# Layer 1: one lane of two banks, and a new order of work on TensorE

### What is the reference?

```python
# per batch: lat, ctx are 128 x 512; 16 heads of 32
kv_in = concat([ctx, lat])                       # 256 x 512
q = lat @ q_w + q_b
k, v = split((kv_in @ kv_w + kv_b))              # per head, 256 x 32 each
p = softmax(where(valid, q @ k.T / 32, -inf))    # per head, 128 x 256; latents' keys are always valid
out = (p @ v) @ out_w + out_b + lat
n = out * rsqrt(mean(out * out) + 1e-6) * postnorm_w
y = gelu(n @ mlp_w1 + b1) @ mlp_w2 + b2 + lat    # 512 -> 2048 -> 512
```

### Which lines change?

Queries, keys, values, hidden blocks and turned latents now share one lane of two banks, 5 and 6, in a fixed order of ten uses a batch (`Lane`, `slot`); the scores have banks 0 to 3 for themselves. A use of the lane waits until the use two before it was read. TensorE's order in `batch` is new: the attention product comes right after the queries, the projection between the two halves of the keys, the turned normed rows between the two halves of the values, and the next batch's turned latents before the last quarter of the second MLP product. The scores wait for the copy of the keys and no longer for that of the values. ScalarE's copies follow that order, and in batch 0 scores and values are interleaved. The helpers of ScalarE take their bank from the lane as those of TensorE do.

```diff
+class Lane:
+
+
+
+    def __init__(self, ready, free, banks, first, per_loop):
+        self.ready, self.free, self.banks, self.first, self.per_loop = ready, free, banks, first, per_loop
+
+    def use(self, i, n):
+
+        at = n if i is None else self.first + n
+        before = n if i is None else self.first + (i - 1) * self.per_loop + n
+        return Slot(self.banks[at % len(self.banks)], before + 1, before + 1 + len(self.banks))
+
+
+class Slot:
+
+
+
+    def __init__(self, bank, made, read):
+        self.bank, self.claim, self.made, self.read = bank, made, made, read
...
-        rings = dict(s=([0, 1, 2, 3], NG), a=([2, 3], 6), o=([4], 2), h=([5, 6], NF // 4), m=([7], 2))
-        S = {k: (sem(f"l1_{k}_psum_ready"), sem(f"l1_{k}_psum_free")) for k in rings}
+        rings = dict(s=([0, 1, 2, 3], NG), o=([4], 2), m=([7], 2))
+        S = {k: (sem(f"l1_{k}_psum_ready"), sem(f"l1_{k}_psum_free")) for k in (*rings, "a")}
+        FRONT = ["latents", "q", "k0", "k1", "v0", "v1", "next_latents"]
+        LOOP = ["q", "k0", "k1", "v0", "v1", "h0", "h1", "h2", "h3", "next_latents"]
+        A = Lane(*S["a"], [5, 6], len(FRONT), len(LOOP))
+
+        def slot(i, name):
+
+            if isinstance(i, int) and i == 0:
+                return A.use(None, FRONT.index(name))
+            if isinstance(i, int) and i == B:
+                return A.use(B, LOOP.index(name) - LOOP.index("h0") - 1)
+            return A.use(i, LOOP.index(name))
+
+        def latents_slot(i):
+
+            if isinstance(i, int) and i == 0:
+                return slot(0, "latents")
+            return slot(i - 1, "next_latents")
...
                 def turn_latents(i):
-                    AL.begin(i)
-                    b = AL.next()
-                    pe.wait_ge(AL.free, AL.count)
-                    if not isinstance(i, int) or i > 0:
-                        pe.wait_ge(SR.free, SR.read(i - 1, NG))
+                    ps = claim(latents_slot(i))
                     pe.wait_ge(s_lat, i + 1)
                     for c in range(NC):
-                        mm = nc.tensor.transpose(PS[b][:, c * P:(c + 1) * P], lat[:, c * P:(c + 1) * P], ident[:, :])
-                    mm.then_inc(AL.ready, 1)
+                        mm = nc.tensor.transpose(ps[:, c * P:(c + 1) * P], lat[:, c * P:(c + 1) * P], ident[:, :])
+                    mm.then_inc(A.ready, 1)
...
                def scores(i, half):
...
-                        pe.wait_ge(A.free, A.read(i, 6))
+                        pe.wait_ge(A.free, slot(i, "k1").read)
...
                def mlp_out(i, j):
...
-                    pe.wait_ge(H.free, H.read(i, j + 1))
+                    pe.wait_ge(A.free, slot(i + 1, f"h{j}").read)
...
-                def mlp(i):
-                    for j in range(1, 4):
-                        hidden(i, j)
-                    for j in range(4):
-                        mlp_out(i, j)
-
                 def batch(i, last=False):
                     queries(i)
-                    keys(i)
                     attend(i - 1)
+                    keys(i, 0)
                     project(i - 1)
-                    values(i)
+                    keys(i, 1)
+                    values(i, 0)
                     turn_normed(i - 1)
+                    values(i, 1)
                     scores(i, 0)
                     hidden(i - 1, 0)
                     scores(i, 1)
-                    mlp(i - 1)
+                    for j in range(1, 4):
+                        hidden(i - 1, j)
+                    for j in range(3):
+                        mlp_out(i - 1, j)
                     if not last:
                         turn_latents(i + 1)
+                    mlp_out(i - 1, 3)
 
                 turn_latents(0)
                 queries(0)
-                keys(0)
-                values(0)
+                keys(0, 0)
+                keys(0, 1)
                 scores(0, 0)
+                values(0, 0)
                 scores(0, 1)
+                values(0, 1)
                 turn_latents(1)
                 with pe.Fori(1, B - 1) as i:
                     batch(i)
@@ -788,13 +819,14 @@
                 attend(B - 1)
                 project(B - 1)
                 turn_normed(B - 1)
-                hidden(B - 1, 0)
-                mlp(B - 1)
+                for j in range(4):
+                    hidden(B - 1, j)
+                for j in range(4):
+                    mlp_out(B - 1, j)
...
                def batch_norm(i, first=False):
...
-                        act.wait_ge(A.free, A.read(i - 1, 1))
...
                 def batch(i, last=False):
                     copy_q(i)
-                    copy_k(i)
+                    copy_k(i, 0)
                     squares(i - 1)
-                    copy_v(i)
+                    copy_k(i, 1)
+                    for n in range(NK):
+                        copy_v(i, n)
                     if not last:
                         batch_norm(i + 1)
                     for g in range(4):
@@ -888,10 +910,14 @@
                 batch_norm(0, True)
                 copy_latents(0)
                 copy_q(0)
-                copy_k(0)
-                copy_v(0)
+                copy_k(0, 0)
+                copy_k(0, 1)
                 batch_norm(1)
-                for g in range(NG):
+                for g in range(4):
+                    exps(0, g)
+                for n in range(NK):
+                    copy_v(0, n)
+                for g in range(4, NG):
                     exps(0, g)
                 copy_latents(1)
                 with act.Fori(1, B - 1) as i:
```

More of the change, by code:

```diff
@@ L530, in _ @@
             def _(sp):
-                A = ring("a")
                 def load_x(i):
@@ L566, in loads @@
                     sp.wait_ge(s_negm, i)
-                    sp.wait_ge(A.free, A.read(i - 1, 6))
+                    sp.wait_ge(A.free, slot(i - 1, "v1").read)
                     load_ctx(i)
@@ L636, in _ @@
                     pe.sem_inc(S[k][1], len(rings[k][0]))
-                SR, A, O, H, M = (ring(k) for k in "saohm")
-                AL = ring("a")
-                def turn_latents(i):
-                    AL.begin(i)
-                    b = AL.next()
-                    pe.wait_ge(AL.free, AL.count)
-                    if not isinstance(i, int) or i > 0:
-                        pe.wait_ge(SR.free, SR.read(i - 1, NG))
+                pe.sem_inc(A.free, len(A.banks))
+                SR, O, M = (ring(k) for k in "som")
@@ L646, in turn_latents, with claim @@
+                def claim(u):
+                    pe.wait_ge(A.free, u.claim)
+                    return PS[u.bank]
+                def turn_latents(i):
+                    ps = claim(latents_slot(i))
                     pe.wait_ge(s_lat, i + 1)
                     for c in range(NC):
-                        mm = nc.tensor.transpose(PS[b][:, c * P:(c + 1) * P], lat[:, c * P:(c + 1) * P], ident[:, :])
-                    mm.then_inc(AL.ready, 1)
+                        mm = nc.tensor.transpose(ps[:, c * P:(c + 1) * P], lat[:, c * P:(c + 1) * P], ident[:, :])
+                    mm.then_inc(A.ready, 1)
@@ L651, in queries @@
                 def queries(i):
[L652 to L656, removed]
+                    ps = claim(slot(i, "q"))
+                    pe.wait_ge(A.free, latents_slot(i).read)
                     for m in range(NC):
                         for c in range(NC):
-                            mm = nc.tensor.matmul(PS[b][:, m * P:(m + 1) * P], q_w[:, c, m * P:(m + 1) * P],
+                            mm = nc.tensor.matmul(ps[:, m * P:(m + 1) * P], q_w[:, c, m * P:(m + 1) * P],
@@ L660, in queries @@
                                                   hT[:, c, P:2 * P], start=(c == 0), stop=(c == NC - 1))
                     mm.then_inc(A.ready, 1)
[L663 to L678, removed]
-                        for c in range(NC):
-                            mm = nc.tensor.matmul(PS[b][:, :], hT[:, c, n * P:(n + 1) * P], v_w[:, c, :],
-                                                  start=(c == 0), stop=(c == NC - 1))
-                        mm.then_inc(A.ready, 1)
+                def keys(i, half):
+                    if half == 0:
+                        pe.wait_ge(s_ctx, 16 * i + 16)
+                    ps = claim(slot(i, f"k{half}"))
+                    for e in range(2):
+                        m = 2 * half + e
+                        for c in range(NC):
+                            mm = nc.tensor.matmul(ps[:, e * 256:(e + 1) * 256], k_w[:, c, m * P:(m + 1) * P],
+                                                  hT[:, c, :], start=(c == 0), stop=(c == NC - 1))
+                    mm.then_inc(A.ready, 1)
@@ L684, in scores, with values @@
+                def values(i, n):
+                    ps = claim(slot(i, f"v{n}"))
+                    for c in range(NC):
+                        mm = nc.tensor.matmul(ps[:, :], hT[:, c, n * P:(n + 1) * P], v_w[:, c, :],
```

(42 more changed lines are left out.)

### What did one profiled run look like?

The page is one execution under the profiler, slowest core; times in us unless marked ns, Lnnn a source line. Parts: engine busy times, 40 slices in busy tenths (PEclk is TensorE's granted clock), DMA queues, the critical chain, the costliest instruction groups (busy, mean ns, idle before and its releaser), DMA issues. The chain is left out here.

```text
span 2369.4 us, 56637 instructions
## 1 busy us (share of the span) xinstructions
PE 2177.4 (92%) x22208; PEld 1581.3 (67%) x22208; DVE 1132.9 (48%) x3132; ACT 1166.2 (49%) x3500; POOL 567.6 (24%) x573
## 2 busy tenths in 40 slices
PE   7886799999999999999668999999999999999986
PEld 3443566666666666666456777777877777777754
DVE  4663333333333333333054556556666555666643
ACT  4553344444444444444023556556665655566554
POOL 0001000000000000000044444433444433344420
PEclk9998899999999999999878999999999999999988
DMA  4531222222222222221331101111101011110100
GB/s 161 174 103 60 53 57 56 56 56 56 56 56 56 55 54 54 56 56 42 107 117 21 22 21 22 26 22 26 21 21 26 16 26 22 26 22 17 23 19 10
DMA packets 157658, 115.51 MB, mean 49 GB/s; under 512 B 87328, under 2 KB 132768, under 8 KB 155168
## 3 DMA queue, kind: packets, MB, share of 16 engines
q1 hardware_dynamic: 147200, 81.94, 13.6%
q10 hardware_dynamic: 8032, 18.35, 2.2%
q0 software_dynamic: 2240, 12.58, 1.6%
HBM read 62.49 MB, written 12.58 MB: 32 GB/s over the span
## 5 line engine op out<-in xcount | busy, mean ns | idle before, releaser
L744 PE MATMUL bank<-normedT,mlp_w 128*128 128x128 f32 x2048 | 242.5, 278 | 18.3 <-ACT geluT L849 17.6
L744 PEld LDWEIGHTS bank<-normedT,mlp_w 128*128 128x128 f32 x2048 | 233.8, 193 | 31.4 <-ACT geluT L849 20.4
L754 PE MATMUL bank<-mlp_w,geluT 128*128 128x512 f32 x512 | 222.4, 592 | 0.0
L1970 ACT ACTIVATE scores<-scores,nmax 128x128 f32<-128x128 f32 x512 | 198.3, 396 | 2.5 <-DVE nmax L2232 2.5
L1458 POOL TENSOR_TENSOR k_even_odd<-k_even_odd,decay_products 128x512 f32<-128x512 f32 x80 | 98.3, 1228 | 327.1 <-PE quad L1654 251.5
L754 PEld LDWEIGHTS bank<-mlp_w,geluT 128*128 128x128 f32 x512 | 96.1, 190 | 114.8 <-issue 114.8
L857 ACT ACTIVATE probs<-probs,nmax 128x256 f32<-128x256 f32 x256 | 126.7, 496 | 26.3 <-DVE nmax L923 25.9
L1386 POOL TENSOR_TENSOR gn_rstd<-gn_var_eps,halfs 128x32 f32<-128x32 f32 x16 | 87.0, 5436 | 170.1 <-DVE gn_var_eps L2155 170.1
L2232 DVE CUSTOM_DVE_ANT_0 scores<-quad,mask 128x128 f32<-128x128 f32 x512 | 110.9, 286 | 32.0 <-PE quad L1773 32.0
L2120 DVE TENSOR_TENSOR rT<-rT,decay_products 128x256 f32<-128x256 f32 x96 | 40.9, 426 | 175.7 <-PE quad L1654 71.7
L923 DVE CUSTOM_DVE_ANT_0 probs<-quad,neg_mask 128x256 f32<-128x256 f32 x256 | 90.8, 420 | 71.1 <-PE quad L697 71.1
(11 more groups left out here) (241 smaller groups left out, 4604.0 us busy)
## 6 DMA issues: line engine op xcount, KB each, us to landing
probsT<-probs_turned_blocks SPq DMA_DIRECT2D x512, 64.0 KB, 2.0
x_in<-in_x SPq DMA_DIRECT2D x32, 256.0 KB, 2.8
mlp_w<-in_mlp_w POOLq DMA_DIRECT2D x8, 1024.0 KB, 5.6
ctx_in<-in_ctx SPq DMA_DIRECT2D x16, 256.0 KB, 2.9
l_out<-wy ACTq DMA_DIRECT2D x16, 256.0 KB, 2.2
wy_in<-l_out SPq DMA_DIRECT2D x16, 256.0 KB, 2.7
hT<-in_ctxT SPq DMA_DIRECT2D x16, 256.0 KB, 3.5
l_out<-l_x ACTq DMA_DIRECT2D x16, 256.0 KB, 2.3
```

The source lines that it names most:

```text
L744: mm = nc.tensor.matmul(PS[b][:, f * P:(f + 1) * P], mlp_w1[:, c, m * P:(m + 1) * P], nT[:, c, :], start=(c == 0), stop=(c == NC - 1))
L754: mm = nc.tensor.matmul(PS[M.bank][:, :], gT[:, f, :], mlp_w2[:, f, :], start=(f == 0), stop=(f == NF - 1))
L1970: ac = nc.scalar.activation(s, s, ACT.Exp, bias=nmax[:, k, 2 * c + e:2 * c + e + 1], scale=-1.0, accum_out=rsum[:, kv, gr:gr + 1])
```

### How long did it take before?

| what | before |
|---|---|
| measured time, median of 3 | 2371.73 us |
| the profiled execution's own time | 2371.22 us |
| its span in the profile | 2369.4 us |
| TensorE busy over the span | 2177.4 us (92%) |
| 320 to 1060 us (13 batches of layer 1): TensorE / ScalarE / VectorE busy, of 740 us | 698.35 / 340.17 / 263.41 us |
| granted TensorE clock in that stretch | 1.00 |
| granted TensorE clock from 200 to 320 us (first batches) | 0.84 |
| one batch of the loop, from one GELU wait to the same one 14 batches on ((1110.49 - 295.63) / 14) | 58.2 us |
| keys of a batch / values / turned latents on TensorE | 7.07 / 7.03 / 0.60 us |
| second MLP product of a batch (four quarters) | 13.90 us |
| wait of the first attention product for its second half of probabilities | 11.42 us |

### What did the forecast say?

TensorE was taken to set layer 1's pace, idle only in four short waits a batch. Terms: 29.7 us off for removed waits, 3 us on, first batches about even; 27 us less expected, predicted 2345 us, range 2336 to 2356.

### Did it help?

New time over old: 0.9877, so faster.

The changed kernel takes 2342.26 us (median, 2341.15 to 2343.98) against 2371.06 us for the kernel before: a ratio of 0.9877, 95% interval 0.986 to 0.9894, or 28.8 us less. The profiled execution took 2343.98 us, with a span of 2342.2 us against 2369.4 us before.

A forecast was written before the change was run, and what follows sets the result against it.

The forecast's parts named there:

- The three removed waits: TensorE's layer 1 loop: waits for turned latents (0.69 us), attention eviction (0.96) and value copy (0.44) go, 2.09 us a batch.
- The new wait for moved probabilities: Attention product's second half: wanted at 37.4 us, data at 37.5 us after first scores; wait of 0.1 to 0.3 us.
- The wait for GELU: Fourth hidden block in each layer 1 batch: its wait of 1.17 us stays, with two banks before and after.
- The first batches: Start of layer 1: scores about 6 us earlier, keys behind the long wait (7 us); about even, perhaps 3 us either way.
- The way to the other side: Loop: moves 3 us later, attention products wait 3.3 us against 2.1 saved, 7 lost at start; about 2393 us.

### Why was the prediction right?

**The main cause.** TensorE set layer 1's pace and stood idle in four places of each batch, waiting for another engine's copy of something that it had just made. Two of these waits (for the turned latents and for the attention eviction) got other matrix work of TensorE's own to cover them, and the third went because the scores stopped waiting for the value copy: in a run with the values in one piece again, that wait dropped and the keys ahead of the attention product, values and turned normed rows took 7.39 us, against 7.40 in the changed kernel. The fourth, for GELU, stayed. That took the period from 58.20 to 56.34 us, 26.2 us in 14 periods, of 28.8 us measured. With the new lane of two banks alone, and the old orders and waits, the kernel took 2370.48 us beside 2370.36 us for the kernel before; the banks by themselves made nothing faster. Whether the new orders would have run as well with the old banks was not tried.

**The three removed waits were named rightly; their sizes were too small.** The prediction took them from the rows of idle time: 0.69, 0.96 and 0.44 us, 2.09 in all. Measured from start to start, the turned latents' slot shrank by 0.86 us and that of values and turned normed rows by 0.50 us. The attention product with the projection shrank from 6.43 us to 1.89 + 3.43 = 5.32 us where nothing was waited for (1.89 us is the product in the kernel with the turned latents moved back), 1.11 us. That is 2.47 us.

**The new wait for moved probabilities was foreseen, and it too was too small.** The forecast put the attention product at 36.4 us after the first scores and its second half's data at 37.5 us, hence 0.1 to 0.3 us. The product began 36.0 us after them (617.13 to 653.17 us): the forecast had added the instructions' durations (0.6 and 3.8 us) to the 32.0 us read in the last batch, where from start to start they take 0.43 and 3.66 us. In a batch in the middle the second half started 1.34 us after the first where half of the product takes 1.89 / 2 = 0.95 us; the waits in the profile were 0.26, 0.41 and once 0.95 us. The gross saving less the shortening of the period, 2.47 - 1.87, puts the mean cost at 0.6 us. The run that moved the turned latents back shows the link: it lost only 0.39 us a batch although its latents' slot grew by 0.86 us, because the wait for the moved probabilities went away. The two sizes were off by 0.4 us each, in opposite directions, and the net, 1.9 us a batch by the forecast and 1.87 us measured, came out that near partly by luck.

**The wait for GELU stayed,** as said: 1.17 us before, 1.20 us after.

**The first batches were called about even, within 3 us; they gave 2.6 us.** The forecast had 6 us gained by earlier scores and 7 us lost by the keys, now behind the first attention product's wait of 11.5 us instead of in it. Counted from the queries of batch 0, that product's second half began after 51.3 us instead of 58.1 us, a gain of 6.9 us; from there to the next scores it took 21.5 us instead of 17.3 us, a loss of only 4.2 us, because this stretch also lost the waits for the eviction and the value copy (1.4 us) and had a granted clock of 0.87 instead of 0.74. With keys and attention product exchanged back (and the values in one piece) the first batches took 82.9 us against 87.3 us, and the period was 56.78 us. So the early attention product is worth 14 x 0.44 = 6.2 us in the loop and gives some 4 of them back at the start. At the end of layer 1, which the forecast left out, the profiled execution lost 1.5 us.

**The way to the other side did not come.** It needed moves 3 us later than in the last batch. From scores to data it is 37.4 us in the changed kernel's last batch and was 37.5 us before, and in the middle the second half started 37.4 us after the scores of its batch (617.13 to 654.51 us). The loads in the queue cost nothing that shows. The time forecast for that way, 2393 us, doesn't follow from its own terms: 2371.7 + 14 x (3.3 - 2.1) + 7 = 2395.5 us.

### What carries over to other kernels?

When an engine that sets the pace waits for a copy of its own last product, put independent work of its own between the two, and check that each wait is for something that is read; here one of three was not. Separating the banks of scores and projections did not help while the order left nothing to run. Before moving a consumer forward, work out when its other inputs are ready: here 7 us of slack were spent and 0.3 to 0.6 us a batch of new wait came back. And list every maker that a piece of filler covers before moving it: one half of the keys covered the attention eviction and the other helped to cover the normed rows, and with both moved away a wait of 0.53 us (0.7 us from start to start) arose that was in nobody's list.

### What did the runs show of the hardware?

A short wait on TensorE costs more than its idle row. A row of 0.69 us lengthened the slot by 0.86 us, one of 0.96 us by 1.11 us, one of 0.44 us by 0.50 us, and a row of 0.26 us made the attention product 0.46 us longer (2.35 against 1.89 us): 0.06 to 0.20 us more. Part of it lies in how a row is counted, from the end that the profile gives the instruction ahead: the four turns of the latents are shown with 0.60 us, and without a wait the next instruction starts 0.43 us after the first of them, 0.17 us ahead of that end. The weight loads show another part: without a wait the first one for the queries started 0.43 us ahead of their first matmul (649.08 and 649.51 us in the changed kernel), after the wait at the same time with it (663.57 and 663.58 us in the kernel before). No run isolates what each is worth. The Trainium skill, "TensorE: Matmul & The Clock Gate", section "Single matmul latency", gives a constant of about 166 ns at the high clock for one bf16 matmul on its own beside its columns' time. By that figure, as an estimate, a stream that stops and starts once loses about 0.17 us; these matmuls are float32, and the slots are near it in three of four cases, which doesn't prove that cause. The Trainium skill, "Perfetto Trace Analysis", section "Per-engine timelines", says that the end of a matmul in a profile is estimated. The difference between rows and slots here is in line with it, so the steps are measured from start to start.

The clock after idle time differed between executions of the same or nearly the same code. In the last stretch of layer 1, with waits of 4.4 and 4.3 us in it, the granted clock was 0.85 before (1127.99 to 1162.13 us) and 0.76 after (1099.49 to 1135.15 us), a mean between the two levels of 1.2 and 2.4 GHz; the stretch up to the last MLP product, counted from the fourth hidden block of batch 15, was 1.5 us longer. In the kernel with keys ahead and values in one piece, whose instructions there are those of the changed kernel, that last stretch took 34.1 us at 0.85 (1100.50 to 1134.57 us) instead of 35.7 us, so the 1.5 us is no cost that can be laid to the change. From the last MLP product of layer 1 to the end, where no kernel was changed, it is 1207.05 us in the changed kernel's profile and 1210.4 us in that of the kernel with keys ahead and values in one piece (2345.0 less 1134.57 us). The first batches took 85.4 us instead of 87.3 us in the kernel with the turned latents moved back, whose order there is nearly that of the changed kernel; so the 4.4 us told above for the keys in the first wait is good to about 2 us, though both kernels with keys ahead show it (83.5 and 82.9 us). The medians of whole kernels say little about differences under 3 us here, and the steps of this study are sized by the period in the trace.
